# Weighted sums of the second layer: one head on 64 rows and 64 columns of TensorE, into two PSUM banks

### What is the reference?

```python
def attention(q, k, v, mask):
    scores = jnp.einsum('bhqd,bhkd->bhqk', q, k) / jnp.sqrt(jnp.float32(HD))
    scores = scores * mask - 10000.0 * (1.0 - mask)
    probs = jax.nn.softmax(scores, axis=-1)
    return jnp.einsum('bhqk,bhkd->bhqd', probs, v)      # <- the weighted sums
...
ctx = merge_heads(attention(split_heads(q), split_heads(k), split_heads(v), ltor_mask))
x = hidden_states + ctx @ w_ao + b_ao
ln_out = layernorm(x, ln2_s, ln2_b)
q = ln_out @ w_q + b_q
k, v = jnp.split(encoder_states @ w_kv + b_kv, 2, axis=-1)
ctx = merge_heads(attention(split_heads(q), split_heads(k), split_heads(v), cross_mask))
x = x + ctx @ w_co + b_co
return x + gelu(layernorm(x, ln3_s, ln3_b) @ w1 + b1) @ w2 + b2
```

### Which lines change?

Each head becomes a matmul of its own on 64 rows and 64 columns: 64 matmuls per call of `weigh` with 17 moving columns, at four positions of the array in turn (two row halves by two column halves). Head 0 of each couple writes bank 5, head 1 bank 6. Bank 5 is now `QK` and bank 4 is `T`, so the sums share a bank with the projected queries and keys. Therefore `weigh` waits until `qs` and `kz` have been read out of `QK`, and the next projections wait until the sums are normalised (`yn`). `vz` loses its zero blocks, and its zero memset.

```diff
-        self.vz = sb(name + "_vz", [P, 2, 2, NH // 2, 2 * (HD + 1)], F32)
+        self.vz = sb(name + "_vz", [P, 2, 2, NH // 2, HD + 1], F32)
...
-        self.product = psum[:, 4, 0:FF // P]
+        self.product = psum[:, 5, 0:FF // P]
...
-    QK, T, Y, VO = psum[:, 4], psum[:, 5], psum[:, 6], psum[:, 7]
-    YV = Y[:, 0:NH * (HD + 1)].rearrange("p (h c) -> p h c", c=HD + 1)
+    T, QK, Y, VO = psum[:, 4], psum[:, 5], psum[:, 6], psum[:, 7]
+    YV = psum[:, 5:7, 0:NH // 2 * (HD + 1)].rearrange("p b (h c) -> p b h c", c=HD + 1)
...
-                for k, a in enumerate((SELF, CROSS)):
-                    nc.gpsimd.memset(a.vz[:], 0.0).then_inc(s_vz0, 1)
-                    pool.wait_ge(s_vz0, 3 * k + 1)
-                    for h2 in range(2):
-                        one = h2 * (HD + 1) + HD
-                        nc.gpsimd.memset(a.vz[S * h2:S * h2 + S, :, :, :, one:one + 1], 1.0).then_inc(s_vz0, 1)
-                        pool.wait_ge(s_vz0, 3 * k + h2 + 2)
+                for a in (SELF, CROSS):
+                    nc.gpsimd.memset(a.vz[:, :, :, :, HD:HD + 1], 1.0).then_inc(s_vz0, 1)
...
-                    at_h = h2 * (HD + 1)
-                    nc.scalar.copy(a.vz[S * h2:S * h2 + S, p % 2, n, :, at_h:at_h + HD], src[:, :, h2]
-                                   ).then_inc(a.done["vz"], 1)
+                    nc.scalar.copy(a.vz[S * h2:S * h2 + S, p % 2, n, :, 0:HD], src[:, :, h2]).then_inc(a.done["vz"], 1)
...
-            nc.vector.reciprocal(a.rden[:], YV[:, :, HD]).then_inc(done["rden"], 1)
+            rden = a.rden[:].rearrange("p (b h) -> p b h", b=2)
+            nc.vector.reciprocal(rden, YV[:, :, :, HD]).then_inc(done["rden"], 1)
...
-            nc.vector.tensor_tensor(a.yn[:].rearrange("p (h d) -> p h d", d=HD), YV[:, :, 0:HD], bc(a.rden[:], 2, HD),
+            nc.vector.tensor_tensor(a.yn[:].rearrange("p (h b d) -> p b h d", b=2, d=HD), YV[:, :, :, 0:HD], bc(rden, 3, HD),
                                     ALU.mult).then_inc(done["yn"], 1)
...
             wait(pe, CROSS.done["kz"], count(i - 1))
+            wait(pe, CROSS.done["yn"], count(i - 3))
+            if a.cross:
+                wait(pe, SELF.done["yn"], count(i))
...
-                            last = mm(Y[S * n:S * n + S, hp * 2 * (HD + 1):(hp + 1) * 2 * (HD + 1)],
-                                      a.pT[:, r, g, S * n:S * n + S], a.vz[:, p % 2, n, hp], start=True, stop=True)
+                            for h2 in range(2):
+                                rows = slice(S * h2, S * h2 + S)
+                                last = mm(psum[S * n:S * n + S, 5 + h2, hp * (HD + 1):(hp + 1) * (HD + 1)],
+                                          a.pT[rows, r, g, S * n:S * n + S], a.vz[rows, p % 2, n, hp], start=True,
+                                          stop=True)
...
                 wait(pe, o.done["yl"], count(b2 + 1))
+                wait(pe, done["qs"], 2 * count(i - 1) if a.cross else count(i + 2))
+                wait(pe, done["kz"], count(i) if a.cross else count(i + 2))
                 weigh(a, b1)
...
         transpose_p(CROSS, B, 1)
+        pe.wait_ge(s_mbf, 1)
         weigh(CROSS, B)
```

More of the change, by code:

```diff
@@ L1151, in after @@
                 act.wait_ge(s_bf, 4)
-                act.wait_ge(s_vz0, 6)
+                act.wait_ge(s_vz0, 2)
         def exp(a, p, j):
```

### What does the profiler show before the change?

How to read it: one execution, slowest core, us unless ns; L and a number is a source line. 1 busy time by engine, 2 the same in 40 slices (tenths; PEclk the granted TensorE clock), 3 DMA queues, 4 the chain that set the end, 5 groups by cost and what they waited for, 6 DMA issues and landing times. The chain is left out here.

```text
span 838.3 us, 28385 instructions
## 1 busy us (share of the span) xinstructions
PE 773.7 (92%) x11300; PEld 672.5 (80%) x11300; DVE 551.7 (66%) x1173; ACT 480.3 (57%) x955; POOL 366.1 (44%) x503
## 2 busy tenths in 40 slices
PE   4899999999999999999995479999999988989997
PEld 3588888888888888888885368888888877889997
DVE  2677777777777777767744357878777766365552
ACT  2355655555655555555553247778787775465442
POOL 3133344323442333433324238888787875412111
PEclk9999999999999999999996689999999998689999
DMA  7311100111101111010002000000000000000001
GB/s 195 91 35 35 35 15 22 34 34 34 30 7 34 34 34 34 9 28 10 10 9 72 14 1 16 18 4 18 16 18 4 18 4 4 3 1 26 27 13 39
DMA packets 31748, 22.73 MB, mean 27 GB/s; under 512 B 13776, under 2 KB 30800, under 8 KB 31632
## 3 DMA queue, kind: packets, MB, share of 16 engines
q1 hardware_dynamic: 28992, 20.51, 8.7%
q10 hardware_dynamic: 2640, 0.53, 0.3%
HBM read 18.67 MB, written 2.10 MB: 25 GB/s over the span
## 5 line engine op out<-in xcount | busy, mean ns | idle before, releaser
L418 DVE TENSOR_REDUCE nmax<-banks 128x4 f32<-128x1024 f32 x128 | 156.5, 1223 | 63.3 <-PE banks L538 63.2
L331 ACT ACTIVATE pt<-banks 128x1024 f32<-128x1024 f32 x128 | 131.1, 1024 | 112.2 <-PE banks L579 112.2
L595 PE MATMUL banks<-vw,pt 128*64 128x65 f32 x4096 | 147.6, 225 | 0.0
L595 PEld LDWEIGHTS banks<-vw,pt 128*64 128x64 f32 x4096 | 129.8, 138 | 17.2 <-ACT pt L331 0.2
L573 PE MATMUL banks<-qh,ch 64*128 64x256 f32 x512 | 91.6, 329 | 0.5 <-ACT pt L331 0.2
L573 PEld LDWEIGHTS banks<-qh,ch 64*128 64x128 f32 x512 | 53.8, 185 | 33.7 <-issue 30.6
L579 PE MATMUL banks<-nm,first_row 64*128 64x256 f32 x512 | 78.7, 279 | 0.0
L577 PE MATMUL banks<-ql,ch 64*128 64x256 f32 x512 | 78.5, 279 | 0.0
L575 PE MATMUL banks<-qh,cl 64*128 64x256 f32 x512 | 78.4, 278 | 0.0
L317 ACT ACTIVATE qh<-banks,qbias 128x512 fp32r<-128x512 f32 x64 | 44.0, 688 | 58.8 <-PE banks L526 58.8
L231 POOL TENSOR_TENSOR rstd<-veps,neghalf 128x2 f32<-128x2 f32 x16 | 11.3, 703 | 151.7 <-DVE veps L402 151.7
(11 more groups left out here) (273 smaller groups left out, 2173.9 us busy)
## 6 DMA issues: line engine op xcount, KB each, us to landing
xd<-in_x SPq DMA_DIRECT2D x32, 128.0 KB, 2.8
cd<-in_ctx SPq DMA_DIRECT2D x32, 128.0 KB, 2.8
w_raw<-in_L_xattn_w SPq DMA_DIRECT2D x2, 1024.0 KB, 5.6
xp<-in_x SPq DMA_DIRECT2D x16, 128.0 KB, 2.1
ctx_tokens<-in_ctx SPq DMA_DIRECT2D x16, 128.0 KB, 2.2
out<-self_pT SPq DMA_DIRECT2D x8, 256.0 KB, 2.1
nm<-nmaxt SPq DMA_DIRECT2D x64, 4.0 KB
w_qkv_raw<-in_L_xattn_w_qkv SPq DMA_DIRECT2D x1, 768.0 KB, 4.9
```

The lines of the kernel that those rows point to most:

```text
L331: nc.scalar.activation(pt[:, slot:slot + 2].rearrange("p e t q -> p e (t q)"), T, ACT.Exp).then_inc(s_exp, 1)
L418: nc.vector.tensor_reduce(out=nmax[:, n, :, j], in_=M.rearrange("p e (t k) -> p e t k", t=QT), op=ALU.max, axis=AX.X, negate=True).then_in ...
L595: last = mm(Y[d % 2][half * 64:half * 64 + 64, at:at + C0 + 1], pt[:, d % 2 * 2 + e, kt, queries:queries + 64], vw[:, p.par, n, kt, 2 * j ...
```

### What were the times without the change?

| | |
|---|---|
| median of 3 runs (lowest to highest) | 839.98 us (839.95 to 841.17) |
| the profiled execution's own time, its span | 840.24 us, 838.3 us |
| PE busy in the span | 773.7 us (92%) |
| busy from 500 to 600 us: PE, DVE, ACT, POOL | 94.37, 78.00, 77.84, 78.66 us |
| granted clock from 500 to 600 us | 1.00 |
| matmuls of `weigh` (L1711), first and last start | 1024, 484.6 and 730.8 us |
| longest regular wait of PE from 430 to 780 us | on DVE `cross_hl` (L1408): 8.7 us in 16 times |
| memsets of both `vz` on POOL | 455.11 to 458.03 us, then POOL waits 9.66 us for DVE |

### What was predicted before the run?

The prediction took TensorE to bound the second layer's attention part. It summed 840 + 2 for the pace of the sums + 18 for the key-read waits, less some 2 us given back, to 858 us, range 849 to 866.

### Faster or slower?

The edit cost 3.2% of the run time.

| | before | after |
|---|---|---|
| median (lowest to highest), 4 runs each | 840.25 us (839.95 to 841.17) | 866.81 us (865.74 to 871.35) |
| ratio after to before, 95% interval | | 1.0321 (1.0287 to 1.0356) |
| profiled execution, its span | 840.24 us, 838.3 us | 867.79 us, 865.8 us |

The page of the changed kernel: the span, the busy shares, and TensorE's busy tenths and granted clock in 40 slices of 21.6 us.

A forecast was written before the change was run, and what follows sets the result against it.

The forecast's parts named there:

- Size of the wait: Attention loop, sums waiting for VectorE's key read: 0.94 us later in a self half, 0.33 us in a cross half.
- Nothing absorbs it: TensorE after the sums: transposes, their parts and next projections follow, so the 0.94 and 0.33 us delays stay.
- waits that give something back: Whole kernel: shifted waits may return some 2 us, taken off the sum.
- When the read can come: Self half: VectorE reads the keys from 598.86 to 599.60, and the read can't come earlier.
- Number of iterations and their sum: Attention loop: about 14 iterations have both key-read waits, 14 x 1.27 = 18 us.
- Pace of 64 narrow matmuls: Sums on TensorE: likeliest about 0.05 us more per call, 32 calls, 2 us.
- The strongest way to the other side: Sums at 10 ns a tile save 13 us, idle time absorbs most waits: 836 us; faster 0.05, within 0.2% 0.04.
- The wait for the normalised sums: Ahead of the next projections on TensorE: costs nothing, as sums are ready at 608.37 and projections start at 608.61.
- the lost memset: Zero memset on GpSimd: idle time followed it, so its removal gives nothing.
- The wait for the hidden bias in the tail: Tail of the kernel, on TensorE: may add 1 us.
- at full granted clock: Second layer's attention part: TensorE is busy 94.37 of 100 us at full clock, so delays in its program delay the iteration.

The follow-up runs named there:

- the filler: The changed kernel with matmuls nobody reads ahead of the wait for kz, 8 in a self half and 3 in a cross half: 856.22 us, ratio 1.0178.

### Why the prediction missed: the waits were seen, the clock was not

The forecast was slower, 858 us with a range of 849 to 866. Measured were 866.81 us, just above it, and the rise of 26.6 us (866.81 - 840.25) is half as large again as the forecast 18.

- **Main cause: the sums now share a bank with the projected keys and wait until VectorE has read them.** That holds, and it is the larger part. With only the waits put into the kernel before, it took 856.62 us against 841.11, 15.5 us more, and an iteration of its attention loop 15.90 us in place of 14.40. With the tiles kept and the key read taken off that bank the iteration was back at 14.39 us and the kernel at 845.22 us.
- **Size of the wait.** The forecast took 0.94 us in a self half of an iteration and 0.33 in a cross half, from the end of VectorE's read of the keys. The traces have 1.10 and 0.50: between the end of the read and the first weight load lie 0.17 us. Of the 1.60 us an iteration keeps 1.50, as TensorE waits 0.08 us less in front of the cross projections (0.39 for 0.47). "Nothing absorbs it" was right to within 0.1 us an iteration, about 1 us in all; the forecast had set 2 us aside for waits that give something back.
- **When the read can come.** The forecast held that the read can't come earlier. The trace doesn't show that. In the kernel before, the last projection into that bank ended at 596.15, ScalarE had read the queries by 596.79, and the read of the keys began at 598.86. From 597.33 on VectorE worked without a pause on what its program has ahead of it: a sum of tokens, a low part and a row maximum. In the changed kernel, too, the read follows these without a pause. Whether it could move ahead of them without a loss elsewhere wasn't tried.
- **Number of iterations and their sum.** 14 times 1.27 was 18 us. With the waits alone 12 periods grew by 16.0 us and the whole kernel by 15.5. The term came near by two errors that partly cancel: ten periods grew by 1.4 to 1.6 us each and the last two by about 0.5, so there were fewer full iterations than 14 and each cost more than 1.27.
- **Pace of 64 narrow matmuls.** The forecast had 0.05 us more for each call of 64, 2 us in all. From their first start to the next group it was 1.05 us against 1.06: nothing. The strongest way to the other side, tiles at 10 ns each, didn't come: 1.05 us / 64 is 16 ns. The Trainium skill, in TensorE: Matmul & The Clock Gate, section Part 3: Packing small matmuls — row/col tiling, says that matmuls on different parts of the array overlap. Twice the number in the same time doesn't settle whether they do here, since each new matmul has half the moving columns (17 for 34); no run takes the two apart.
- **The wait for the normalised sums costs nothing, nor does the lost memset bring anything.** The first holds: they are ready at 607.38 and the projections start at 607.75. For the second the kernel with the tiles alone, which lacks the memset too, shows no gain. The wait for the hidden bias in the tail, which the forecast gave up to 1 us, shows no cost there either: that kernel took 140.5 us from its last self sums to the end, the kernel before 141.2.
- **The step that failed is the first one: that TensorE works in the attention part "at full granted clock", taken over unchanged into the kernel after.** The sum has no term for the clock. In the changed kernel it fell to its low level three times between 546 and 700 us, and each such iteration became 3 us longer: two took 18.9 us where their neighbours took 15.9, the third 18.2 where the same one took 15.2 with the waits alone. That is 9 us of the 25.0 by which the 12 periods between the self sums at 530.83 and 726.15 us grew. The other 16.0 are what the waits alone add. Another 1.5 us came at the border of the two layers, in code that the change doesn't touch: the 32 bias products up to the next transpose took from 445.06 to 450.19, 5.13 us, against 3.59 before. From 444 to 450 us the clock was 0.75 there and 0.82 before. With the waits alone, with the tiles alone and with the dummy matmuls it took about 3.6 us there too, so this can be chance of the one profiled execution. With the waits alone and no fall in the loop the rise was 15.5 us, which lies inside the forecast's range; the falls took the whole change beyond it.
- **What makes the clock fall.** Neither half of the change did it in the running loop. With the waits alone TensorE was busy for 140.02 us from 530 to 690 us and the clock was 1.00 throughout. With the tiles alone it fell once, from about 517 us while the loop fills, and not in the loop after it; the total was 4.1 us longer. With both it fell three times, with TensorE busy for 140.63 us of the same stretch (a busy time that the slower matmuls of the low level lengthen). With dummy matmuls in the standing time, the tiles kept, it didn't fall in the loop at all and the kernel took 856.22 us. So in this loop it took the standing time and the change of the sums together: alone they cost 15.5 and 4.1 us, together 26.6. Why they do isn't shown, and which property of the new sums matters (their rows, their moving columns, their two banks) wasn't tried. Nor do falls need narrow tiles everywhere: from 450 to 460 us, between the layers, the kernel before was busy for 2.55 us and its clock was 0.50. The falls are read from one profiled execution of each kernel. The mean granted clock of all timed runs bears them out in part: 0.945 to 0.954 with the whole change, the lowest, 0.957 to 0.958 with the tiles alone, 0.963 to 0.969 with the waits alone, 0.968 to 0.970 with the filler. It isn't a measure of the loop alone, as the kernel before, with no fall from 500 to 700 us, has 0.961 to 0.963; its clock is low from 700 to 750 us. The changed kernel's slowest run, 871.35 us, is also that of the lowest clock.

The Trainium skill, in TensorE: Matmul & The Clock Gate, section What's actually happening, states that a clock gate passes fewer pulses depending on how busy TensorE has lately been, with a full and a half level. The trace agrees with two levels (starts of 256-column matmuls 0.12 or 0.21 us apart). In the runs here busy time alone doesn't tell the kernels apart: from 530 to 690 us TensorE was busy for 140.02 us with the waits alone, at 1.00, and for 140.63 us with the whole change, at 0.94.

The wait for the key read could look needless, as the sums write columns 0 to 135 of the bank and the keys lie in columns 256 to 511; the queries lie in columns 0 to 255, where the sums overwrite them. The Trainium skill, in PSUM — Partial Sum Buffer, section PSUM bank collisions raise a hardware error, says that TensorE writing and VectorE reading one bank on the same partitions at once is an error even at disjoint columns. No run here shows that, as all keep the wait or take the read away.

### What carries over to other kernels?

Tiles on different rows, here with one bank for each head of a couple, cost no time in the loop by themselves (64 narrow matmuls took 1.05 us, 32 wide ones 1.06), but a second bank borrowed from another product brings that product's reader onto TensorE's path: look in the timeline at when that read ends against when the new writer would start, and add the 0.17 us measured here from there to the first weight load. In a loop that TensorE bounds, such a wait can be paid nearly in full in every iteration (1.50 of 1.60 us here). And where a change both leaves TensorE standing and makes its matmuls narrow, let the forecast have a term for its clock, here 3 us for each time it fell in the loop.

### What did the runs show of the hardware that was not expected?

- In this loop the clock fell only with two things together: the same standing time of 1.02 us in each self half left the clock at 1.00 with 32 sums on 128 rows, and went with three stretches at about half clock (0.53 from 549 to 556 us) with 64 sums on 64 rows and in two banks. The page's slices show it only as 8s among 9s; shorter windows show it plainly:

```profile
549.00:556.00 7.00, 6.69 (x32) 6.72 (x33) 2.57 (x8) 3.08 (x10) 3.32 (x4) 0.53 0.00 0
```

- Useless work can win time: 8 dummy matmuls in a self half and 3 in a cross half brought the kernel from 1.0321 to 1.0178 of the kernel before.
- 64 matmuls of 64 rows and 17 moving columns take as long (1.05 us) as 32 of 128 rows and 34 columns (1.06 us).
- The standing time was booked as "issue" in the trace, not as a wait for VectorE: 17.7 us in 26 times between 430 us and the end. What shows whom TensorE waited for is the time from the end of the key read to the first weight load, 0.17 us in both halves; with dummy matmuls in the wait it was 0.07 us. The lines for this wait and for the longest one on VectorE that is booked as such:

```profile
PE banks L1710 <- issue: 17.7, 26, 1.1
PE banks L1587 <- DVE cross_hl L1402: 7.6, 16, 1.0
```
